# Mamba output projection of the later sequences as three fp32r products of split operands, in place of one float32 product

### What is the reference?

```python
# hidden_states: (b, l, 256) after layer norm; D_INNER = 64 heads x 64 = 4096
proj = hidden_states @ in_proj_w
gate, hbc, dt = ...                      # gate: 4096 columns
x, B, C = silu(causal_conv(hbc)) split
...                                      # chunked scan: Y_diag + Y_off
yh = (Y_diag + Y_off).reshape(b, l, H, P) + D_param[None, None, :, None] * x
yr = yh.reshape(b, l, D_INNER)
hidden = yr * silu(gate)
var = mean(hidden * hidden, axis=-1, keepdims=True)
hidden = hidden * rsqrt(var + EPS) * norm_w
return hidden @ out_proj_w               # (4096 x 256)
```

### What was edited?

For sequences two to four the output projection becomes `mm3` on `hid_r` (high and low part of `hid`) and `wo_r` (high and low part of the weights): 12 matmuls of 256 columns per pair. In these sequences ScalarE makes the high part of `hid` (`hid_high`, ahead of `squares`), VectorE the low part of the first 256 positions (`hid_low_a`, between `conv_end` and `mixed`), GpSimd that of the other 256 (`hid_low_b`, between `carry_states` and `add_squares`). The first sequence still multiplies in float32, and makes the split weights besides: a second scaled copy on ScalarE and a subtraction on VectorE (`out_low`). `out_split` holds both parts, so that its stores and fetches are of twice the size. `raw_out` and `wo_n` move into the memory of the last two attention heads' results, `hid_r` into that of the attention's probabilities, and two of the four parts of the next sequence's input move with it. `gated` of the later sequences waits for the low parts of the pair before and not for its projection.

```diff
@@ -105,8 +105,7 @@
         w_r = sb("w_r", [P, 2, 2, 3, KT, P], F32R)
         w_r_flat = [[w_r[:, a, i, :, :, :].rearrange("p m k e -> p (m k e)") for i in range(2)] for a in range(2)]
 
-        raw_out = sb("raw_out", [P, 2, D])
-        wo_n = sb("wo_n", [P, 2, D])
+        wo_r = sb("wo_r", [P, 2, 2, D], F32R)
         xn_r = sb("xn_r", [P, 2, KT, W], F32R)
         neg_max = sb("neg_max", [P, 2, NT])
         total = sb("total", [P, 2, NT])
@@ -121,6 +120,10 @@
         f_at = n_mix + n_xw + n_ffn
         f_th = shared[:, f_at:f_at + 2 * W].rearrange("p (a w) -> p a w", a=2)
         f_silu = shared[:, f_at + 2 * W:f_at + 4 * W].rearrange("p (a w) -> p a w", a=2)
+        hid_at = (NH - 2) * W
+        raw_out = shared[:, hid_at:hid_at + W].rearrange("p (a d) -> p a d", a=2)
+        wo_n = shared[:, hid_at + W:hid_at + 2 * W].rearrange("p (a d) -> p a d", a=2)
+        HALF = W // 2
         x2 = sb("x2", [P, NT, D])
 
@@ -138,7 +141,8 @@
         k_r = place_r[:, 2 * W:4 * W].rearrange("p (i w) -> p i w", i=2)
         v_r = place_r[:, 4 * W:8 * W].rearrange("p (a i t e) -> p a i t e", a=2, i=2, t=NT)
         prob_r = place_r[:, 8 * W:8 * W + 2 * NP].rearrange("p (i n) -> p i n", i=2)
-        xn_next_at = ((KT * F, 8 * W + KT * F), (9 * W + KT * F, 8 * W))
+        xn_next_at = ((3 * W, 8 * W + KT * F), (9 * W + KT * F, 2 * W))
+        hid_r = place_r[:, 8 * W:10 * W].rearrange("p (i w) -> p i w", i=2)
 
         def xn_next(i, k):
 
@@ -319,7 +327,7 @@
         grow_rows = nc.dram_tensor("grow_rows", [NB, MH, W], F32, kind="Internal").ap()
         cum_rows = nc.dram_tensor("cum_rows", [NB, MH, W], F32, kind="Internal").ap()
         gu_kept = nc.dram_tensor("gu_kept", [2, P, KT * F], F32, kind="Internal").ap()
-        out_split = nc.dram_tensor("out_split", [NPAIR, P, D], F32, kind="Internal").ap()
+        out_split = nc.dram_tensor("out_split", [NPAIR, P, 2 * D], F32, kind="Internal").ap()
 
         def first(b):
 
@@ -339,6 +347,9 @@
 
         def pair_kept(n):
             return pair_split[bass.ds(n, 1), :, :, :].rearrange("h p i w -> p (h i) w")
+
+        def out_w(par):
+            return wo_r[:, par, :, :].rearrange("p i d -> p (i d)").bitcast(F32)
 
         def out_kept(n):
             return out_split[bass.ds(n, 1), :, :].rearrange("h p w -> p (h w)")
@@ -396,6 +407,8 @@
 
             def out_load(n, par):
 
+                if isinstance(n, int) and n == 0:
+                    sp.wait_ge(s_ffn_hid, FT + 2)
                 sp.wait_ge(s_out_ready, n + 1)
                 sp.dma_start(raw_out[:, par, :], w_out[bass.ds(n, 1), :, :].rearrange("h p d -> p (h d)")).then_inc(out_in[par], 16)
 
@@ -408,8 +421,8 @@
                 sp.dma_start(pair_kept(n), pair_w(par)).then_inc(w_saved[par], 16)
 
             def out_save(n, par):
-                sp.wait_ge(s_out_ready, n + 3)
-                sp.dma_start(out_kept(n), wo_n[:, par, :]).then_inc(out_saved[par], 16)
+                sp.wait_ge(s_out_low, n + 1)
+                sp.dma_start(out_kept(n), out_w(par)).then_inc(out_saved[par], 16)
 
             def qk_fetch(h, par):
                 sp.dma_start(pair_w(par), head_kept(h)[:, :, 0:2 * D]).then_inc(w_fetched[par], 16)
@@ -423,7 +436,7 @@
             def out_fetch(b, n, par):
 
                 sp.wait_ge(s_projected, b * NPAIR + n + 1)
-                sp.dma_start(wo_n[:, par, :], out_kept(n)).then_inc(out_fetched[par], 16)
+                sp.dma_start(out_w(par), out_kept(n)).then_inc(out_fetched[par], 16)
 
             def next_heads(b, par):
 
@@ -647,6 +660,12 @@
                 pool.wait_ge(s_summed, N + b + 1)
                 pool.tensor_tensor(sumsq[:], sumsq[:], square, ALU.add).then_inc(s_summed, 1)
 
+            def hid_low_b(b, n):
+
+                pool.wait_ge(s_hid_hi, (b - 1) * NPAIR + n + 1)
+                pool.tensor_tensor(hid_r[:, 1, HALF:W], hid[:, HALF:W], hid_r[:, 0, HALF:W].bitcast(F32),
+                                   ALU.subtract).then_inc(s_hid_low_b, 1)
+
             def normalised(b, begin=False):
 
                 rstd_of(b * 3, 0, NT)
@@ -695,6 +714,8 @@
                 def pair(n, par, ahead, before=1):
                     carry_states(b, n)
                     if before > 0:
+                        if not first(b):
+                            hid_low_b(b, n - 1)
                         add_squares(b, n - 1)
                     weigh_x(b, n + 1, 1 - par)
                     if ahead and first(b):
@@ -716,7 +737,11 @@
                 pair(NPAIR - 3, 1, False)
                 pair(NPAIR - 2, 0, False)
                 carry_states(b, NPAIR - 1)
+                if not first(b):
+                    hid_low_b(b, NPAIR - 2)
                 add_squares(b, NPAIR - 2)
+                if not first(b):
+                    hid_low_b(b, NPAIR - 1)
                 if not last:
                     add_squares(b, NPAIR - 1)
                 pool.wait_ge(s_ms_ready, b + 1)
@@ -1030,14 +1055,20 @@
 
                 N = b * NPAIR + n
-                pe.wait_ge(s_hid_ready, N + 2)
                 if first(b):
+                    pe.wait_ge(s_hid_ready, N + 2)
                     pe.wait_ge(s_out_ready, n + 3)
+                    for t in range(NT):
+                        ins = mm(out_tile((6, 7), t), lhsT=hid[:, t * P:(t + 1) * P], rhs=wo_n[:, par, :],
+                                 start=begin and t % 2 == 0, stop=last, skip_group_check=True)
                 else:
                     pe.wait_ge(out_fetched[par], (N - NPAIR - par + 2) * 8)
-                for t in range(NT):
-                    ins = mm(out_tile((6, 7), t), lhsT=hid[:, t * P:(t + 1) * P], rhs=wo_n[:, par, :],
-                             start=begin and t % 2 == 0, stop=last, skip_group_check=True)
+                    pe.wait_ge(s_hid_low_a, N - NPAIR + 1)
+                    for t in range(NT):
+                        if t == NT // 2:
+                            pe.wait_ge(s_hid_low_b, N - NPAIR + 1)
+                        ins = mm3(out_tile((6, 7), t), lambda i: hid_r[:, i, t * P:(t + 1) * P], lambda i: wo_r[:, par, i, :],
+                                  begin and t % 2 == 0, last, skip_group_check=True)
                 ins.then_inc(s_projected, 1)
 
             def first_qk(b):
@@ -1208,7 +1239,15 @@
                 act.wait_ge(s_projected, n + 1)
                 if not isinstance(n, int) or n > 1:
                     act.wait_ge(out_saved[par], (n - par) * 8)
+                A(wo_r[:, par, 0, :], raw_out[:, par, :], ACT.Copy, scale=norm_sb[:, bass.ds(n, 1)])
                 A(wo_n[:, par, :], raw_out[:, par, :], ACT.Copy, scale=norm_sb[:, bass.ds(n, 1)]).then_inc(s_out_ready, 1)
+
+            def hid_high(b, n):
+
+                N = b * NPAIR + n
+                act.wait_ge(s_hid_ready, N + 2)
+                act.wait_ge(s_projected, N + 2)
+                A(hid_r[:, 0, :], hid, ACT.Copy).then_inc(s_hid_hi, 1)
 
             def squares(b, n):
                 N = b * NPAIR + n
@@ -1360,6 +1399,8 @@
                         act.wait_ge(s_state_ev, N + 2)
                         conv_tanh(K + n + 3, bank[2])
                     if not begin:
+                        if not first(b):
+                            hid_high(b, n - 1)
                         squares(b, n - 1)
                     if more:
                         gate_tanh(b, n + 1, 1 - par)
@@ -1386,6 +1427,8 @@
                 pair(NPAIR - 3, 1, True, True, False)
                 pair(NPAIR - 2, 0, True, False, False)
                 pair(NPAIR - 1, 1, False, False, False)
+                if not first(b):
+                    hid_high(b, NPAIR - 1)
                 if not last:
                     v_high(b + 1, 0, 0, 0)
                 squares(b, NPAIR - 1)
@@ -1675,10 +1718,23 @@
                     def gated():
                         dve.wait_ge(s_base_done, N + 2)
                         dve.wait_ge(s_squared, N + 1)
-                        dve.wait_ge(s_projected, N + 2)
+                        begin = isinstance(n, int) and n == 0
+                        if first(b) or begin:
+                            dve.wait_ge(s_projected, N + 2)
+                        if not first(b) and not (b == 1 and begin):
+                            dve.wait_ge(s_hid_low_a, N - NPAIR)
+                            dve.wait_ge(s_hid_low_b, N - NPAIR)
                         tt(hid, bank[5][:], gate[:, par, :], ALU.mult).then_inc(s_hid_ready, 1)
 
                     return base, gated
+
+                def hid_low_a(n):
+
+                    low_of(hid_r[:, 1, 0:HALF], hid[:, 0:HALF], hid_r[:, 0, 0:HALF], s_hid_hi, (b - 1) * NPAIR + n + 1, s_hid_low_a)
+
+                def out_low(n, par):
+
+                    low_of(wo_r[:, par, 1, :], wo_n[:, par, :], wo_r[:, par, 0, :], s_out_ready, n + 3, s_out_low)
 
                 def pair(n, par, more, ahead, begin=False):
                     if not begin:
@@ -1687,6 +1743,8 @@
                         gated()
```

(12 more changed lines are left out.)

### What does the profiler show before the change?

The page is one execution under the profiler, slowest core; times in us unless marked ns, Lnnn a source line. Parts: engine busy times, 40 slices in busy tenths (PEclk is TensorE's granted clock), DMA queues, the critical chain, the costliest instruction groups (busy, mean ns, idle before and its releaser), DMA issues.

```text
span 1881.1 us, 42153 instructions
## 1 busy us (share of the span) xinstructions
PE 1852.5 (98%) x12602; PEld 1577.5 (84%) x12602; DVE 1503.0 (80%) x2736; ACT 1238.0 (66%) x2867; POOL 827.9 (44%) x1005
## 2 busy tenths in 40 slices
PE   8999999999999999999999999999999999999998
PEld 7888788888888878888888887888888888788886
DVE  6886778888788568888888846988878883788886
ACT  4664489999455247888755524888865551588885
POOL 2110279998200026777710002777770000277776
PEclk9999999999999999999999999999999999999999
DMA  6330468887422125556632212666652321365663
GB/s 242 125 125 1 157 221 262 263 262 240 150 78 89 54 82 193 205 207 217 211 99 78 78 54 82 224 205 208 215 190 90 89 67 54 111 217 205 207 214 113
DMA packets 157193, 290.76 MB, mean 155 GB/s; under 512 B 12944, under 2 KB 83792, under 8 KB 157008
## 3 DMA queue, kind: packets, MB, share of 16 engines
q1 hardware_dynamic: 157136, 290.04, 46.6%
HBM read 248.70 MB, written 38.14 MB: 152 GB/s over the span
## 4 chain that ended last, share of the span: by engine, by line
PE 91%; DVE 4%; ACT 3%; issue 1%; POOL 1%; POOLq 0%; DVEq 0%; ACTq 0%
PE bank L745 42%; PE bank L1039 12%; PE bank L1026 7%; PE bank L1006 6%; PE both L745 5%; PE bank L855 4%; PE bank L1015 4%; PE bank L998 3%; PE bank L904 2%; PE both L855 1%; PE bank L823 1%; PE bank L829 1%; DVE place_r L1418 1%; ACT place_r L1151 1%; PE bank L920 1%
## 5 line engine op out<-in xcount | busy, mean ns | idle before, releaser
L745 PE MATMUL bank<-xn_r,w_r 128*128 128x512 f32 x2268 | 566.6, 398 | 0.0
L745 PEld LDWEIGHTS bank<-xn_r,w_r 128*128 128x128 f32 x2268 | 412.6, 188 | 82.8 <-issue 0.2
L1502 DVE SCALAR_TENSOR_TENSOR conv_acc<-bank,conv_sb,conv_acc 128x511 f32<-128x511 f32 (+2 forms) x408 | 304.1, 745 | 44.7 <-DVE conv_acc L1502 17.3
L605 POOL TENSOR_TENSOR rstd<-var_eps,minus_half 128x4 f32<-128x4 f32 (+2 forms) x12 | 9.7, 807 | 608.3 <-DVE var_eps L1431 608.3
L1039 PE MATMUL bank<-wo_n,place 128*128 128x256 f32 x1024 | 242.4, 380 | 2.3 <-DVE place L1679 2.3
L626 POOL TENSOR_TENSOR c_grow<-c_grow,c_t 128x768 f32<-128x768 f32 x128 | 234.1, 1829 | 23.9 <-DMA c_grow<-grow_rows 23.8
L1151 ACT ACTIVATE place_r<-bank 128x512 fp32r<-128x512 f32 (+1 forms) x320 | 158.7, 556 | 125.8 <-PE bank L745 101.2
L1418 DVE TENSOR_TENSOR place_r<-bank,place_r 128x512 fp32r<-128x512 f32 (+1 forms) x320 | 186.3, 631 | 62.9 <-ACT place_r L1151 62.9
L1039 PEld LDWEIGHTS bank<-wo_n,place 128*128 128x128 f32 x1024 | 184.8, 190 | 22.8 <-DVE place L1679 2.7
L745 PE MATMUL bank<-place_r 128*128 128x512 f32 (+3 forms) x960 | 188.5, 337 | 8.4 <-DVE place_r L1418 6.1
L745 PEld LDWEIGHTS bank<-place_r 128*128 128x128 f32 x960 | 151.6, 188 | 26.5 <-DVE place_r L1418 11.1
(11 more groups left out here) (168 smaller groups left out, 3432.9 us busy)
## 6 DMA issues: line engine op xcount, KB each, us to landing
place_r<-cum_rows SPq DMA_DIRECT2D x128, 512.0 KB, 4.4
c_grow<-grow_rows SPq DMA_DIRECT2D x128, 384.0 KB, 3.5
w_r<-pair_split SPq DMA_DIRECT2D x96, 512.0 KB, 3.7
w_r<-qkv_split SPq DMA_DIRECT2D x48, 512.0 KB, 4.0
pair_split<-w_r SPq DMA_DIRECT2D x32, 512.0 KB, 3.4
qkv_split<-w_r SPq DMA_DIRECT2D x16, 768.0 KB, 3.9
w_r<-qkv_split SPq DMA_DIRECT2D x48, 256.0 KB, 3.2
wo_n<-out_split SPq DMA_DIRECT2D x96, 128.0 KB, 2.0
```

Of the source, the lines that this page charges most:

```text
L745: ins = mm(out, lhsT=w(a), rhs=m(b), start=(start and i == 0), stop=(stop and i == 2), **kw)
L1502: stt(out=conv_acc[:, back:W], in0=src[:, 0:W - back], scalar=conv_sb[:, ch, TAPS - 1 - back:TAPS - back], in1=conv_acc[:, back:W], op0=AL ...
```

### How long did it take before?

| what | value |
|---|---|
| time, median of 3 runs (lowest, highest) | 1881.78 us (1881.58, 1882.3) |
| the profiled execution's own time | 1882.84 us |
| its span in the profile | 1881.1 us |
| PE busy | 1852.5 us (98%) |
| DVE busy | 1503.0 us (80%) |
| ACT busy | 1238.0 us (66%) |
| POOL busy | 827.9 us (44%) |
| granted TensorE clock, mean | 0.999 of full speed |
| chain that ended last: PE; of it the output projection (L1039) | 91%; 12% |
| L1039 PE MATMUL | x1024, 242.4 us busy |
| L1211 ACT, 128x256, `wo_n` from `raw_out` | 0.50 us each |
| L1219 ACT, 128x512, square of `hid` | 0.62 us each |
| L1418 DVE, 128x512 mostly, low part by subtraction | 0.63 us each |

### Did it help?

The kernel now needs 1.2% more time.

The changed kernel takes 1905.34 us (median of 4 runs, 1904.32 to 1906.43) against 1882.04 us before: a ratio of 1.0124, with a 95% interval of 1.011 to 1.0138. It is 23.3 us slower. The profiled execution took 1904.32 us, and its span is 1902.6 us, 21.5 us more than before.

A forecast was written before the change was run, and what follows sets the result against it. The prediction took TensorE to bound the pair loop before the change and VectorE the later pairs after it, at about 7.27 us. Terms of -20 + 5 + 2, given as -13 to -15 us, led to 1867 us, range 1853 to 1880.

The forecast's parts named there:

- TensorE limits the pairs before the change, and the split product is shorter: Pair loop: TensorE always busy; split product 1.48 us instead of 1.82, saving 0.34 us per pair, at most 33 us.
- VectorE becomes the limit of the later pairs: Later sequences: VectorE needs 7.2 to 7.3 us per pair beside TensorE's 7.15, and sets the pace.
- VectorE's pace there is 7.27 us, so that 20 us are gained: Later sequences: pairs at about 7.27 us on VectorE, a gain of 0.22 us x 93 pairs = 20 us.
- the 0.35 us lost between steps: Later pairs: some 0.35 us that VectorE loses between dependent steps, on top of 6.93 us busy.
- The estimate of the subtraction: Later pairs, VectorE: subtracting 256 columns adds about 0.34 us, half of the 0.63 us of 512 columns and a little.
- In the first sequence ScalarE is nearly full, and its second copy costs about 5 us: First sequence: second scaled copy adds 0.50 us to ScalarE's 7.11; pairs about 7.6 to 7.7 us, 5 us lost.
- the pair that the forecast put at 7.52 us: First sequence before the change: one pair taken as 7.52 us, with ScalarE busy for 7.11 us of it.
- The longer way at the end of each sequence costs about 2 us in all: Each sequence's end: a copy and a subtraction between gated values and last projection, about 2 us in all.
- The sum: Whole kernel: -20 + 5 + 2, given as -13 to -15 us.
- The strongest rival named: New VectorE and GpSimd steps lengthen the states-convolution loop: pairs 7.6 us, kernel about 1895 us; any slowdown over 0.2%: chance 0.09.

### Why was the prediction wrong?

The forecast was 1867 us, in a range of 1853 to 1880; the kernel went from 1882.04 to 1905.34 us.

The main cause of the measured outcome: the new subtraction on VectorE in the first sequence has both inputs in SBUF and stands where GpSimd is nearly always at work, and it waits for GpSimd inside the instruction. From 260 to 420 us it takes 415 to 2089 ns there, 918 on average. With its first operand from PSUM instead (and one convolution tap earlier) it took 412 to 416 ns, though GpSimd was at work beside it each time, the first 30 steps of the first sequence went from 235.11 back to 223.79 us (223.28 before the change), and the kernel from 1905.34 to 1898.76 us. Where the store of these weights was put behind the load of the growth rows, the same swap of the operand took the kernel from 1930.78 to 1895.24 us.

Step by step:

- **TensorE limits the pairs before the change, and the split product is shorter.** Right. Before the change the output projections of the fourth sequence begin 7.48 or 7.49 us apart, with 1.82 us for the float32 product. The new one takes about 1.6 us from its first matmul to the next block's (1.59 to 1.71), where 1.48 was forecast; what the rest is was not tried.
- **VectorE becomes the limit of the later pairs.** Right for the changed kernel: when its subtraction was made 0.22 us shorter by an operand from PSUM, the step lost the same. The two limits lie close together, though. With the float32 product put back and all the splitting kept, the kernel took 1906.07 us, within a microsecond of the changed one, and TensorE set the pace again at 7.49 us. So what the split product saved was idle time.
- **VectorE's pace there is 7.27 us, so that 20 us are gained.** This step failed, and with the gain the sign. The steps alternate between 7.30 and 7.76 us, about 7.53 on average against 7.49 before. The busy time was forecast well, at 6.93 us per pair; it is 6.98 (166.81 of 180 us). The term that was too small is the 0.35 us lost between steps, which measures 0.55. In every second pair VectorE loses 0.25 us more ahead of `hid` (1.03 us from the operation before it to `hid`, where the other pair has 0.78). The kernel before has such a gap too, 0.19 us of idle time in every second pair, behind a TensorE that was the limit; what causes it was not tried. In the same step it loses about 0.23 us in the subtraction, which begins 0.09 us after GpSimd's addition to the chunk state. The estimate of the subtraction, half of one of 512 columns that reads PSUM, is right for an operation with one operand in PSUM (0.35 us from start to start) and not for this one. With the first operand from PSUM the later pairs alternate between 7.30 and 7.53 us, the 93 steps take 685.90 us where the kernel before took 688.22, and the kernel took 1898.46 us. So even then the later sequences would have gained 2.3 us, not 20.
- **In the first sequence ScalarE is nearly full, and its second copy costs about 5 us.** This step failed too, and it is where most of the time went. With both copies in place and the subtraction reading PSUM, ScalarE is busy 157.6 of 160 us and the 30 steps cost only 0.5 us more than before. ScalarE had 8.7 us of 160 free, 0.41 per pair, and the copy takes 0.40 from start to start and not 0.50; the pair that the forecast put at 7.52 us takes 7.49. The forecast had no term at all for the subtraction on VectorE in the first sequence, where VectorE was busy 141 of 160 us, and that is where 11.3 of the first 11.8 us went.
- **The longer way at the end of each sequence costs about 2 us in all.** Too little. The three stretches between sequences cost 1.4 us and the end 2.3, and the step before the end costs 1.6, with TensorE idle for 1.97 us ahead of its projection. The very last projection starts 1.96 us after `hid` and no longer 0.75 us, as a copy and a subtraction stand between. TensorE had idled 2.80 us before it, and the granted clock in the window 1892 to 1896 is 0.59, so most of it at the lower level of 1.2 GHz (before the change it was 1.00 in the window with the last projection); its 12 matmuls take 2.7 us, where the 8 of before took 1.83.
- **The last step of the first sequence had no term.** It takes 10.23 us and took 7.55. The store of the third last weights waits for their subtraction and stands ahead of the next sequence's first weights in SyncE's queue, which are now issued 4.9 us after the third last `hid` and were issued 0.8 us after it before, and TensorE idles for 2.93 us. This was read from the traces and not tried by itself. The step also varies: in two further kernels whose first sequence is the same as in the changed one it took 9.62 and 13.54 us. In the longer one TensorE idled 3.51 us, the granted clock was 0.50 in a window of 4 us just behind, and the 12 matmuls there took 5.46 us instead of 3.03. The length of the idle time does not decide it alone, as in one kernel the clock fell to 0.50 after 2.69 us and in the changed one it stayed at 1.00 after 2.93. So whole kernels can differ by 4 us through this step alone, and the steps before it are the better measure.
- **The sum.** Its terms, -20 + 5 + 2, give -13 us and so 1869; the forecast used the -15 of its range. This does not matter beside the rest.
- **The strongest rival named** was a loop by way of the states and the convolution that makes a pair 7.6 us long and the kernel about 1895 us (0.4 us over 7.27 would be 7.67). It was not this: the later pairs lost only 0.04 us each against the kernel before, half of what VectorE's longer step has over the shorter one is the wait inside its subtraction, and the first sequence lost its time on VectorE.

The port behind it: the Trainium skill, in SBUF — State Buffer, section Who interferes with whom, says that a VectorE instruction with two SBUF inputs contends with a GpSimd instruction that reads SBUF. The same page, in SBUF: two separate sides, says that whichever of the two starts first gets the shared pair of ports for its whole length, and that the other fully blocks. These runs agree: a subtraction of one column took 1.25 us, and ended 0.02 us after a GpSimd operation that had begun 0.05 us before it. In the changed kernel all 26 subtractions of 256 columns that began during a GpSimd operation ended 0.27 to 0.29 us after it. The section Who interferes with whom also says that the order of issue decides who is blocked; here GpSimd's own subtraction of 256 columns, begun after VectorE's, took 0.92 us beside it in most pairs, and 0.73 to 0.75 us in nearly all of them once VectorE's read PSUM.

### What carries over to other kernels?

Before adding an operation on VectorE, look at where its inputs lie and at what GpSimd is doing at that place of the schedule. Before the change every VectorE operation of this loop had an input in PSUM, and GpSimd was busy for 145.70 of 160 us beside them without slowing the loop. The first one that reads two SBUF tensors pays for it: its cost is what is left of the GpSimd operation under way, and hardly depends on its own size. Reading one input from PSUM, where the value happens to be there, takes the cost away. A saving on the limiting engine is worth only its distance to the next one, and that one's pace is to be summed from start to start over a whole turn of the loop, here two pairs, and not from busy times over one.

### What did the runs show of the hardware?

- A VectorE subtraction of 128x256 from SBUF and SBUF took 415 ns alone and, from 260 to 420 us, 1966 to 2092 ns in each pair when it began just after a GpSimd multiplication of 1.85 us; one of 128x1 took 148 ns alone and up to 1825. The profile counts that wait as busy time: VectorE shows 154.09 of 160 us in the kernel of 1930.78 us, and no wait is listed before the operation. What gives it away is the spread in the duration of an operation of fixed size.
- Removing a wait made the kernel slower. With the store behind the growth rows, so that these come in time, GpSimd began its longest operation just before VectorE's subtraction in every pair, and the step went from 7.84 (235.11 / 30) to 8.65 us.
- ScalarE at 157.6 of 160 us (98%) hardly slowed the loop: its 30 steps took 223.79 us, against 223.28 with ScalarE at 151.31 of 160.
